# Attention steps: denominators and values ahead of the query product, the output chain ahead of the rotation

## What was changed

On TensorE, `values` of the sequence before moves ahead of the query product, and the matmuls that spread its inverse denominators move from inside the key and value product to inside the query product, ahead of its last quarter. `subtract_max` moves ahead of the transposes of the next x. On VectorE, `invert` moves ahead of `split_max`, `output` ahead of the store of the query, and `split_output` and the store of keys and values ahead of the rotation. On ScalarE, `round_output` moves ahead of `store_nmt`, and the first half of the exponentials ahead of the copy of the next x. No operation is added or removed.

```diff
--- before.py
+++ after.py
@@ -715,14 +715,13 @@
                     output_deviations(0, 4, 1)
                 if not is_first(n):
                     store_scale(n - 1)
-                store_nmt(n)
-                if not is_first(n):
                     for half in range(2):
                         round_output(n - 1, half)
+                store_nmt(n)
+                exps(n, 0)
                 if has_second(n):
                     project_x(n + 2)
-                for half in range(2):
-                    exps(n, half)
+                exps(n, 1)
                 if not is_last(n):
                     store_qkt(n + 1)
 
@@ -878,15 +877,21 @@
 
             def step(n, b):
                 maxima(n)
-                if is_last(n):
+                if not is_first(n):
                     invert(n - 1)
                 split_max(n)
+                if not is_first(n):
+                    for half in range(2):
+                        output(n - 1, half)
                 if not is_last(n):
                     store_q(n + 1)
-                    if not is_first(n):
-                        invert(n - 1)
                 else:
                     output_inverse(0, 4, 1)
+                if not is_first(n):
+                    for half in range(2):
+                        split_output(n - 1, half)
+                if not is_last(n):
+                    store_kv(n + 1, 1 - b)
                 if is_at(n, 1):
                     inverse_deviations(4, 8, 4)
                     shift(4, 8, 4)
@@ -896,13 +901,6 @@
                 if not is_last(n):
                     rotate_sin(n + 1)
                     rotate_query(n + 1)
-                if not is_last(n):
-                    store_kv(n + 1, 1 - b)
-                if not is_first(n):
-                    for half in range(2):
-                        output(n - 1, half)
-                    for half in range(2):
-                        split_output(n - 1, half)
                 if not is_last(n):
                     turn_key(n + 1)
                     rotate_key(n + 1)
@@ -980,15 +978,15 @@
                                                 stop=(k == KD - 1 and i == 2))
                 last.then_inc(done, 1)
 
-            def project_kv(n, between=None):
-
+            def project_kv(n):
                 pe.wait_ge(xlo_done, n + 1)
-                product(ps_x1[:, 0:2 * KV], D, NQKV, kv_mm, between)
-
-            def project_q(n):
+                product(ps_x1[:, 0:2 * KV], D, NQKV, kv_mm)
+
+            def project_q(n, between=None):
+
                 pe.wait_ge(xlo_done, n + 1)
                 wait(pe, qkt_out, n)
-                product(ps_x2[:], 0, D, q_mm)
+                product(ps_x2[:], 0, D, q_mm, between)
 
             def transpose_qk(n):
                 pe.wait_ge(rot_done, n + 1)
@@ -1073,19 +1071,18 @@
 
             def step(n, b):
                 scores(n)
-                if not is_last(n):
-                    project_q(n + 1)
                 if not is_first(n):
                     values(n - 1, 1 - b)
                 if is_last(n):
                     spread_inverse(n - 1)
                 else:
-                    project_kv(n + 1, None if is_first(n) else n - 1)
+                    project_q(n + 1, None if is_first(n) else n - 1)
+                    project_kv(n + 1)
                 transpose_max(n)
                 scores_t(n)
+                subtract_max(n)
                 if has_second(n):
                     transpose_x(n + 2)
-                subtract_max(n)
                 for r in range(REP):
                     if r == REP - 1:
                         if not is_last(n):
```

## The program it belongs to

```python
h = tok_ref(x, ...)                                # embedding, two-layer MLP by codebook
h = h + attn_ref(layernorm(h), Wq, bq, Wk, bk, Wv, bv, Wo, bo)
h = h + ffn_ref(layernorm(h), w_gate_up, w_proj)   # ternary weights, silu gate, rms norm

def attn_ref(x, ...):                              # x: 16 sequences x 128 tokens x 512
    q = (x @ Wq + bq).reshape(B, T, 16, 32)
    k = (x @ Wk + bk).reshape(B, T, 4, 32)
    v = (x @ Wv + bv).reshape(B, T, 4, 32)
    q, k = rope(q), rope(k)                        # rounded to bfloat16
    # each key and value head serves 4 query heads
    qk = where(causal, q k^T, -inf)
    attn = softmax(qk) * 512 ** -0.5
    return (attn v).reshape(B, T, 512) @ Wo + bo
```

## Baseline

| quantity | before |
|---|---|
| time, median of three runs | 747.31 us (747.18 to 747.37) |
| profiled execution, its own time | 742.32 us |
| its span | 740.6 us |
| TensorE matmuls busy | 705.0 us (95%) |
| VectorE busy | 504.4 us (68%) |
| ScalarE busy | 374.2 us (51%) |
| GpSimd busy | 151.7 us (20%) |
| granted TensorE clock, mean | 0.991 |
| first and last score product start | 160.8 and 359.7 us |

### One profiled run, no edit

One profiled execution on the slowest core, in us unless ns is written; L12 is line 12 of the kernel. 1 busy time (PEld: TensorE's weight loads), 2 busy tenths in 40 slices (PEclk: granted clock), 3 DMA queues, 4 the chain that ended last, 5 costly groups with the idle time before them and its releaser, 6 DMA issues.

```text
span 740.6 us, 13551 instructions
## 1 busy us (share of the span) xinstructions
PE 705.0 (95%) x4667; PEld 380.4 (51%) x4677; DVE 504.4 (68%) x928; ACT 374.2 (51%) x537; POOL 151.7 (20%) x146
## 2 busy tenths in 40 slices
PE   8999999987999999999898899999999999999997
PEld 4444444664666666666554444444544454444443
DVE  1867778787899788888777886983255532554751
ACT  4666667424536435353555675662166612665310
POOL 6000000271121221212103332441024300333000
PEclk9999999998999999999999999999999999999999
DMA  8589886260000001000001100000000000000011
GB/s 254 164 248 278 237 259 190 95 190 2 1 2 2 2 1 57 0 0 1 1 2 57 58 30 28 1 1 14 30 14 0 0 29 29 0 0 0 1 57 57
DMA packets 25768, 44.24 MB, mean 60 GB/s; under 512 B 5216, under 2 KB 7040, under 8 KB 25728
## 3 DMA queue, kind: packets, MB, share of 16 engines
q1 hardware_dynamic: 24448, 39.52, 17.4%
q0 software_dynamic: 1280, 4.20, 2.0%
HBM read 31.12 MB, written 12.58 MB: 59 GB/s over the span
## 4 chain that ended last, share of the span: by engine, by line
PE 76%; DVE 12%; ACT 5%; issue 4%; DMA 2%; SPq 1%; POOL 0%; DVEq 0%; ACTq 0%; POOLq 0%
PE p_row L483 14%; PE ps_gate L1571 13%; PE ps_up L1571 12%; PE ps_y L1493 7%; PE ps_x L979 7%; PE ps_den L1069 6%; PE ps_up L1501 2%; PE ps_y L1501 2%; PE ps_gate L1501 2%; PE ps_den L1047 2%; DVE rden L838 1%; DVE r_sin L793 1%; DMA h<-in_L_ffn_w_gate_up_dram 1%; PE p_q L492 1%; DVE negmax L820 1%
## 5 line engine op out<-in xcount | busy, mean ns | idle before, releaser
L483 PE MATMUL p_row<-h,act_t 128*128 128x512 f32 x256 | 114.9, 596 | 0.1
L1244 POOL TENSOR_TENSOR wqkv_raw<-wqkv_raw 128x512 f32<-128x512 f32 x56 | 76.1, 1358 | 126.7 <-ACT wqkv_raw L1310 126.7
L1571 PE MATMUL ps_gate<-x_hi,w_gu_t 128*128 128x512 f16 x256 | 98.0, 383 | 1.1 <-DVE x_lo L1336 1.1
L1571 PE MATMUL ps_gate<-x_lo,w_gu_t 128*128 128x512 f16 x256 | 97.8, 382 | 0.0
L1571 PE MATMUL ps_up<-x_lo,w_gu_t 128*128 128x512 f16 x256 | 97.0, 379 | 0.0
L1571 PE MATMUL ps_up<-x_hi,w_gu_t 128*128 128x512 f16 x256 | 97.0, 379 | 0.0
L1428 DVE TENSOR_TENSOR hid<-ps_up,wqkv_raw 128x512 f32<-128x512 f32 (+1 forms) x64 | 44.2, 690 | 67.8 <-ACT wqkv_raw L1289 34.6
L483 PEld LDWEIGHTS p_row<-h,act_t 128*128 128x128 f32 x256 | 46.8, 190 | 51.5 <-issue 50.5
L1310 ACT ACTIVATE wqkv_raw<-hid 128x512 f32<-128x512 f32 (+1 forms) x64 | 40.3, 630 | 40.3 <-DVE hid L1428 39.9
L692 ACT COPY scale<-ps_den 128x512 f32<-128x512 f32 x15 | 8.8, 586 | 92.8 <-PE ps_den L1059 92.8
L1271 ACT CAST hn_hi<-hn_f 128x512 f32 (+1 forms) x64 | 39.3, 616 | 25.7 <-DVE hn_f L1343 22.0
(11 more groups left out here) (207 smaller groups left out, 1386.4 us busy)
## 6 DMA issues: line engine op xcount, KB each, us to landing
h<-in_L_ffn_w_gate_up_dram SPq DMA_DIRECT2D x16, 512.0 KB, 7.1
token_table<-h SPq DMA_DIRECT2D x32, 256.0 KB, 4.1
h<-in_L_tok_W_dram SPq DMA_DIRECT2D x7, 1024.0 KB, 8.1
qp_raw<-in_L_ffn_w_proj_dram SPq DMA_DIRECT2D x8, 512.0 KB, 3.7
out_dram<-wo_raw SPq DMA_DIRECT2D x16, 256.0 KB, 2.0
b_bc<-in_L_tok_b_dram SPq DMA_DIRECT2D x8, 256.0 KB, 6.0
h<-in_L_tok_W_dram SPq DMA_DIRECT2D x4, 256.0 KB, 3.9
wqkv_raw<-in_L_attn_Wq_dram SPq DMA_DIRECT2D x1, 1024.0 KB, 7.2
```

What stands on the lines that cost most here:

```text
L483: last = nc.tensor.matmul(p_row[:, j % 2], act_t[:, c % 2, m, j * P:(j + 1) * P], w2[:, c % 2, m], start=(m == 0), stop=(m == KD - 1))
L1244: nc.gpsimd.tensor_tensor(acc, acc, sq[:, b], ALU.add).then_inc(acc_done, 1)
L1571: last = nc.tensor.matmul(bank[:, b], w_gu_t[:, k, bass.ds(col, P)], x[:, m % 2, k], start=(k == 0 and x is x2_hi), stop=(k == KD - 1 and ...
```

## On the chip

New time over old: 1.0077, so slower.

The changed kernel takes 750.83 us (median of 20 runs, 748.89 to 754.36), and the kernel before, run beside it, 745.26 us (20 runs, 741.83 to 747.37). The ratio is 1.0077, 95% interval 1.0062 to 1.0093: slower by 0.8%, about 5.6 us. The profiled execution of the changed kernel took 749.09 us, with a span of 747.3 us. It executes as many instructions as before (13551). TensorE's matmuls are busy for 701.5 us instead of 705.0, and VectorE for 515.3 us instead of 504.4, with no work added.

The account below looks back on a forecast made before the run. TensorE was taken to set the pace of a steady step, 12.88 us. Losses of 2.9 us against 4.4 us gained at the start gave net −1.5 us, hence 745.3 us, range 742.3 to 748.8.

Parts of the forecast that it names:

- three new waits on TensorE: In a steady step, waits the change adds; taken against the output product's removed wait, +0.16 us a step, 1.3 us in eight.
- the values for the residual: Steady step, TensorE: values write the bank the residual reads, which ends at 256.82 against 256.61; about 0.29 us lost with hand-over.
- the transposed maxima for the late query: Steady step, TensorE: transposes of the maxima overwrite the query's bank and wait some 0.2 us for its store, ending at 263.5.
- the copy of these maxima: Steady step: copy of the transposed maxima is no longer hidden by the x transposes, 0.1 us lost.
- the 0.16 us wait that goes: Steady step, TensorE: the output product's wait for the second half of the output's split, 0.16 us, is removed.
- The early steps: Four steps with extra statistics on VectorE: about 0.4 us lost in each, 1.6 us together.
- The start: First step's 3.21 us wait for the exponentials loses 2.5 us, second's 0.95 us goes; with a later step, 4.4 us gained.
- a later one with a table load: Later step with a table load: another 0.9 us expected to go, counted in the 4.4 us gain.
- The 0.5 us for a faster query product: Query product after a shorter idle: may run faster and add 0.5 us to the net gain of 1.5 us.
- The way to the other side: Steady waits of 0.4 us instead of 0.16 in all twelve steps, first step gives back only 2 us: 749.5 us.

## Review

### Why the prediction was wrong

I had forecast 745.3 us, a small gain, with 748.8 us as the upper end; the kernel took 750.83 us and is 0.8% slower.

**The main cause.** The new order starts GpSimd's cosine product, released by the query's store, together with VectorE's split of the output (the subtraction of the rounded output from the output, in two halves). The half that began 0.17 us after GpSimd's product took 1.50 us, where it takes 0.42 us alone. In that order the store of keys and values stands behind the split, and TensorE's x transposes behind the store: 8.6 us of waiting in 13 steps. With GpSimd's product cut to 32 of 512 columns the new order took 739.1 us, and the old order with the same cut 741.6 us. With the product whole and only the store of keys and values put ahead of the split it took 744.9 us, level with the kernel before.

The Trainium skill's page "SBUF — State Buffer" (section "SBUF: two separate sides") says that VectorE and GpSimd share a pair of ports as an exclusive lock, held for a whole instruction, against a VectorE operation with two SBUF inputs when the GpSimd operation reads SBUF. The trace agrees: the split's two halves, which read two SBUF tiles, ended at 265.43 us, 0.29 us behind the end of GpSimd's product at 265.14 us.

**The step that failed.** I had listed three new waits on TensorE: of the values for the residual (0.29 us), of the transposed maxima for the late query (0.2 us), and for the copy of these maxima (0.1 us). I took them, less the 0.16 us wait that goes, for 0.16 us a steady step. The terms as listed add up to 0.43 us, and the prediction does not work out how they come to 0.16. But the loss was elsewhere: the steady step grew by 0.81 us, and up to 0.69 us of it is the wait of the x transposes for the stored keys and values, which was not among the three. The forecast gave the split no time of its own, and in the new order it took 1.83 us instead of 0.76. Eight steady steps cost 6.5 us, where I had put 1.3. The first two of the listed waits measured 0.29 and 0.16 us, and with GpSimd's product cut the new order's steady step is 13.04 us, 0.12 us above that of the kernel before and 0.17 us above the old order with the same cut. The old profile held the warning: in the first step a sine product of 0.76 us took 1.84 us beside the same GpSimd product.

**The early steps.** For the second to fifth step, which carry extra statistics on VectorE, I had set 0.4 us each. The third to fifth cost 1.02, 1.27 and 1.24 us. With GpSimd's product cut the same steps cost -0.16, 0.24 and 0.23 us, so about 1 us of each is what VectorE loses beside GpSimd's product. Putting the store ahead of the split does not give it back there: 0.57, 1.17 and 1.12 us remain.

**The start.** I had set a gain of 2.5 us for the first step, 0.95 for the second and 0.9 for a later one with a table load, 4.4 in all. The steps became shorter by 2.92, 0.91 and 0.24 us, 4.1 in all, with what the new order loses in them already taken off. So the sum held, but the reason was shown, and in part, for the first step alone. With the two moves by themselves, subtraction and exponentials ahead of the x work, the old kernel took 741.9 us; its first step fell by 1.86 us, and both later waits for the exponentials stayed at 0.95 us. In the whole new order with GpSimd's product cut 0.37 and 0.36 us of them are left, and in the changed kernel nothing, where TensorE has just stood 0.69 us for the x transposes. That the second step came out as forecast is partly luck.

**The 0.5 us for a faster query product** was not gained. The first six matmuls of the second step's query product took 2.71 us before and 1.50 us after the change, as I had hoped, but the lower level of TensorE's clock fell on the denominators and values, which now stand ahead of it: they took 3.24 us, where a steady step takes 1.86. The last section has the rows.

**The way to the other side** that I had named was steady waits of 0.4 us instead of 0.16 and a first step that gives back only 2 us. I put it at 749.5 us, which lies beyond the range I gave; its terms add up to 749.2. The longer steady steps came, at 0.81 us and for another reason, and the first step gave back more, not less.

### What to carry to other kernels

When an order is changed, do not only follow who waits for whom: lay the operations that will now run side by side on VectorE and GpSimd next to each other, and look in the old trace for a VectorE instruction whose longest duration is far above what it takes at other times, because such a pairing is already priced there. Here it was the sine product (1.84 against 0.76 us), and not the split itself, which never took more than 0.43 us a half in the old order. An operation that such a pairing can lengthen should not stand ahead of a store that TensorE waits for; here exchanging those two was worth 5.9 us, by the medians. A cut of the suspected partner in both the old and the new order tells an order's own cost from the cost of the company it puts an operation in.

### What the runs showed of the hardware that was not expected

- VectorE's subtraction of two SBUF tiles, 128x256, took 0.42 us alone and up to 1.50 us beside a GpSimd product of 1.28 us, which itself grew to 1.38 us. The VectorE half that began second ended 0.29 us behind GpSimd's product. In two other places it was 0.28 us: in the split with the store ahead of it (277.06 against 276.78 us), and in the first step's sine product of the kernel before (167.47 against 167.19 us).
- A cast of 128x128 from SBUF took 0.23 us alone and 0.60 us beside it. A reciprocal that reads PSUM took 0.96 us beside it and 0.95 us alone.
- With the first step's idle time shortened, TensorE's lower clock was gone from that step, but not from the next. Below are the first two steps before and then after (window, its length, busy us and instructions of PE, PEld, DVE, ACT and POOL, granted clock, DMA share, GB/s). After the change the first step has the full clock (1.00 instead of 0.86 on average), and the second is at 0.89, where it was at 0.90. In the kernel before with only the subtraction and the first exponentials moved up, TensorE stood 1.07 us for the exponentials instead of 3.21, and the two steps still showed 0.85 and 0.89.

```profile
160.80:173.90 13.10, 7.86 (x97) 5.43 (x99) 9.96 (x23) 5.72 (x8) 4.49 (x4) 0.86 0.23 65
173.90:189.60 15.70, 14.36 (x163) 9.70 (x149) 11.81 (x30) 9.05 (x13) 2.55 (x2) 0.90 0.01 2
```

```profile
160.70:170.80 10.10, 7.68 (x93) 5.38 (x93) 9.15 (x22) 5.53 (x8) 4.08 (x4) 1.00 0.29 81
170.80:185.70 14.90, 14.12 (x153) 9.47 (x157) 12.22 (x29) 8.87 (x13) 2.59 (x2) 0.89 0.01 2
```

- What ran at the lower level (1.2 GHz) changed. In the kernel before it was the first six matmuls of the query product, 174.43 to 177.14 us (granted clock 0.50 throughout):

```profile
174.43 0.80 PE L979 MATMUL ps_x<-wqkv_hi,x_hi 128*128 128x512 f32 x1
175.02 0.63 PE L979 MATMUL ps_x<-wqkv_hi,x_lo 128*128 128x512 f32 x1
...
177.14 0.40 PE L979 MATMUL ps_x<-wqkv_hi,x_hi 128*128 128x512 f32 x1
```

In the changed kernel it was for the most part the denominators and values, 171.38 to 174.62 us (granted clock 0.50 from 171.4 to 173.7 us). The same two took 270.74 to 272.60 us in a steady step, the last two rows:

```profile
171.38 1.94 PE L1045 MATMUL ps_den<-p,den_ones 128*32 128x128 f32 x32
173.08 1.60 PE L1050 MATMUL ps_o<-p,v 128*32 128x512 f32 x8
174.62 0.50 PE L977 MATMUL ps_x<-wqkv_hi,x_hi 128*128 128x512 f32 x1
...
176.12 0.40 PE L977 MATMUL ps_x<-wqkv_hi,x_hi 128*128 128x512 f32 x1
...
271.61 1.07 PE L1050 MATMUL ps_o<-p,v 128*32 128x512 f32 x8
272.60 0.50 PE L977 MATMUL ps_x<-wqkv_hi,x_hi 128*128 128x512 f32 x1
```
